# Operand stacks of an attention kernel filled by 10 transfers a round in place of 24

**Profiler page.** The page is one execution under the profiler, slowest core; times in us unless marked ns, Lnnn a source line. Parts: engine busy times, 40 slices in busy tenths (PEclk is TensorE's granted clock), DMA queues, the critical chain, the costliest instruction groups (busy, mean ns, idle before and its releaser), DMA issues. The chain is left out here.

```text
span 1478.5 us, 26463 instructions
## 1 busy us (share of the span) xinstructions
PE 1325.4 (90%) x8628; PEld 818.5 (55%) x8628; DVE 1007.7 (68%) x2231; ACT 695.0 (47%) x1330; POOL 536.1 (36%) x607
## 2 busy tenths in 40 slices
PE   6999999999984799888898989788399999999994
PEld 5999999999981223333333333222256555544442
DVE  6566666666651778988797888694267775577775
ACT  3433443344332367777686767567144444222221
POOL 2211121112103412466767676544100000377774
PEclk9999999999995799999999999899599999999997
DMA  7960000000005354361716254300278888567898
GB/s 213 407 243 1 0 0 0 0 0 0 0 2 108 68 83 89 54 138 46 142 38 125 67 90 92 62 10 6 72 280 283 283 283 279 171 189 189 185 174 93
DMA packets 99821, 168.82 MB, mean 114 GB/s; under 512 B 20143, under 2 KB 61494, under 8 KB 96534
## 3 DMA queue, kind: packets, MB, share of 16 engines
q1 hardware_dynamic: 90518, 152.18, 36.5%
q0 software_dynamic: 9216, 15.58, 7.0%
HBM read 95.97 MB, written 74.97 MB: 116 GB/s over the span
## 5 line engine op out<-in xcount | busy, mean ns | idle before, releaser
L1197 DVE TENSOR_REDUCE nm<-ps_m 128x1 f32<-128x512 f32 x512 | 328.4, 682 | 83.3 <-PE ps_m L754 80.6
L937 ACT ACTIVATE ex<-ps_e 128x512 f32<-128x512 f32 x512 | 288.3, 597 | 121.4 <-PE ps_e L769 119.1
L754 PE MATMUL ps_m<-stack 96*128 96x512 bf16 x512 | 200.9, 397 | 48.1 <-DVE nm L1197 29.5
L1779 POOL DMA_INDIRECT got<-expert_out,idx x144 | 142.6, 990 | 260.5 <-DMA expert_out<-yt 216.9
L769 PE MATMUL ps_e<-stack 98*128 98x512 bf16 x512 | 197.3, 387 | 13.5 <-ACT ex L937 10.8
L209 PE MATMUL y<-conv_w,X 128*128 (+1 forms) x1536 | 183.1, 276 | 0.0
L209 PE MATMUL y<-conv_w,hidden 128*128 (+1 forms) x1536 | 182.0, 275 | 0.0
L209 PEld LDWEIGHTS y<-conv_w,X 128*128 128x128 f32 x1536 | 177.9, 193 | 0.0
L161 POOL TENSOR_TENSOR X<-X,gb 128x512 f32<-128x512 f32 x64 | 66.4, 1038 | 306.0 <-PE y L209 306.0
L209 PEld LDWEIGHTS y<-conv_w,hidden 128*128 128x128 f32 x1536 | 176.6, 192 | 0.0
L1064 POOL DMA_INDIRECT dispatched<-R,sidx x144 | 142.2, 987 | 62.1 <-issue 52.0
(11 more groups left out here) (208 smaller groups left out, 1966.7 us busy)
## 6 DMA issues: line engine op xcount, KB each, us to landing
dispatched<-zrow SPq DMA_DIRECT2D x48, 512.0 KB, 5.8
stack<-parts_scratch SPq DMA_DIRECT2D x192, 128.0 KB, 6.1
rows<-dispatched SPq DMA_DIRECT2D x32, 768.0 KB, 5.2
expert_out<-yt SPq DMA_DIRECT2D x32, 768.0 KB, 3.8
gates_spread<-dense_gates SPq DMA_DIRECT2D x128, 128.0 KB, 3.6
parts_scratch<-parts SPq DMA_DIRECT2D x32, 384.0 KB, 2.8
wgu<-in_experts_gu SPq DMA_DIRECT2D x64, 128.0 KB, 2.0
wdn<-in_experts_down SPq DMA_DIRECT2D x64, 64.0 KB, 1.8
```

The lines of the kernel that those rows point to most:

```text
L754: pe.matmul(ps_m[M_BANK[u]][:], stack[par][2 * mp_][0:KT, h, q * P:(q + 1) * P], stack[par][2 * mp_ + 1][0:KT, h, :], start=True, stop=Tru ...
L937: act.activation(ex[:, 4 * (c % 2) + u % 4, :], ps_e[u % 2][:], ACT.Exp, scale=float(HD) ** -0.5).then_inc(exp_done, 1)
L1197: dve.tensor_reduce(nm[:, g % 2, u:u + 1], ps_m[M_BANK[u]][:], AX.X, ALU.max, negate=True).then_inc(max_ready, 1)
L1779: pool.indirect_dma_start(got[m % NG][:, k, :], None, dram["rows_y"], bass.IndirectOffsetOnAxis(ap=idx[:, m, k:k + 1], axis=0)).then_inc(g ...
```

**Old kernel.**

| what | us |
|---|---|
| median of three executions | 1477.38 |
| the profiled execution | 1480.27 |
| span of its profile | 1478.5 |
| TensorE busy | 1325.4 |
| VectorE busy | 1007.7 |
| ScalarE busy | 695.0 |
| GpSimd busy | 536.1 |
| first attention product begins at | 477.08 |
| last attention product begins at | 1030.8 |

**Computes.**

```python
q1 = heads(x @ Q1_w.T)
k1 = heads(x @ K1_w.T + K1_b)
q2 = heads(x @ Q2_w.T)
k2 = heads(x @ K2_w.T + K2_b)
a1 = softmax(einsum('bhqd,bhkd->bhqk', q1, k1) / scale)
a2 = softmax(einsum('bhqd,bhkd->bhqk', q2, k2) / scale)
attn = a1 - lam * a2
```

**Modification.** The six terms are put in another order, so that terms that stand together use parts that can be read by one transfer. For the keys the three parts are stored in another order as well (middle part last: `PLACE` says where each part goes). `STACK_LOADS` lists the transfers of a q stack (two) and of a k stack (three): first term, number of terms, stored parts. A source can be repeated (a broadcast) or strided over the parts. The semaphore counts follow. Each product of parts that was summed before is summed now.

```diff
-Q_PART = (0, 0, 1, 1, 0, 2)
-K_PART = (0, 1, 0, 1, 2, 0)
+Q_PART = (0, 1, 0, 1, 0, 2)
+K_PART = (0, 0, 1, 1, 2, 0)
+PLACE = ((0, 1, 2), (1, 2, 0))
+STACK_LOADS = (((0, 4, (0, 1, 0, 1)), (4, 2, (0, 2))),
+               ((0, 2, (1, 1)), (2, 2, (2, 2)), (4, 2, (0, 1))))
...
             def load_stack(b, j, par):
...
-                for k in range(TERMS):
-                    part = (Q_PART, K_PART)[j % 2][k]
-                    sp.dma_start(stack[par][j][k * HD:(k + 1) * HD],
-                                 dram["parts"][j, part].rearrange("(d h) t -> d h t", h=HEADS)
+                image = dram["parts"][j].rearrange("a (d h) t -> (a d) (h t)", h=HEADS)
+                for k, count, spans in STACK_LOADS[j % 2]:
+                    src = image[spans[0] * HD:(spans[0] + 1) * HD]
+                    if len(spans) == 2 and spans[0] == spans[1]:
+                        src = src.unsqueeze(0).to_broadcast([2, HD, HEADS * S])
+                    elif len(spans) == 2:
+                        src = dram["parts"][j].rearrange("a (d h) t -> a d (h t)", h=HEADS)[
+                            spans[0]:spans[1] + 1:spans[1] - spans[0]]
+                    elif len(spans) == 4:
+                        src = image[0:2 * HD].unsqueeze(0).to_broadcast([2, 2 * HD, HEADS * S])
+                    sp.dma_start(stack[par][j][k * HD:(k + count) * HD].rearrange("p h t -> p (h t)"), src
                                  ).then_inc(loaded[j], 16)
...
-                                pe.wait_ge(loaded[j], 16 * TERMS * (t + 1))
+                                pe.wait_ge(loaded[j], 16 * len(STACK_LOADS[j % 2]) * (t + 1))
...
-                act.activation(parts[:, j % 2, 0, :], psC[:], f, **bias).then_inc(hi_ready, 1)
+                act.activation(parts[:, j % 2, PLACE[j % 2][0], :], psC[:], f, **bias).then_inc(hi_ready, 1)
```

More of the change, by code:

```diff
@@ L624, in keep_parts @@
                 if not (isinstance(b, int) and b == 0):
-                    sp.wait_ge(loaded[j], 16 * TERMS * b).then_inc(sp_passed, 1)
+                    sp.wait_ge(loaded[j], 16 * len(STACK_LOADS[j % 2]) * b).then_inc(sp_passed, 1)
                 sp.dma_start(dram["parts"][j].rearrange("a p t -> p a t"), parts[:, j % 2]).then_inc(stored[j], 16)
@@ L904, in middle @@
                 act.wait_ge(rest_ready, n + 1)
-                act.activation(parts[:, j % 2, 1, :], rest[:], ACT.Copy).then_inc(mid_ready, 1)
+                act.activation(parts[:, j % 2, PLACE[j % 2][1], :], rest[:], ACT.Copy).then_inc(mid_ready, 1)
             def values(b, par):
@@ L1017, in take_rest @@
                 pool.wait_ge(parts_ready, 4 * b + j).then_inc(pool_passed, 1)
-                pool.tensor_tensor(rest[:], q32[:], parts[:, j % 2, 0, :], ALU.subtract).then_inc(rest_ready, 1)
+                pool.tensor_tensor(rest[:], q32[:], parts[:, j % 2, PLACE[j % 2][0], :], ALU.subtract).then_inc(rest_ready, 1)
             def low(b, j):
                 pool.wait_ge(mid_ready, 4 * b + j + 1).then_inc(pool_passed, 1)
-                pool.tensor_tensor(parts[:, j % 2, 2, :], rest[:], parts[:, j % 2, 1, :], ALU.subtract
+                pool.tensor_tensor(parts[:, j % 2, PLACE[j % 2][2], :], rest[:], parts[:, j % 2, PLACE[j % 2][1], :], ALU.subtract
                                    ).then_inc(parts_ready, 1)
@@ L1154, in take_rest @@
                     dve.wait_ge(parts_ready, n)
-                dve.tensor_tensor(rest[:], q32[:], parts[:, j % 2, 0, :], ALU.subtract).then_inc(rest_ready, 1)
+                dve.tensor_tensor(rest[:], q32[:], parts[:, j % 2, PLACE[j % 2][0], :], ALU.subtract).then_inc(rest_ready, 1)
             def first():
```

**Forecast.** It took a ring of TensorE, VectorE and ScalarE to bound the steady attention rounds, with only the loads at the stage's start exposed: 1.5 us from each of two waits, 1477.4 - 3 = 1474.4 us, range 1470.0 to 1478.5.

**Effect.** Change in run time: +21.0%.

The changed kernel takes 1788.13 us (median of four, 1781.21 to 1791.9), the kernel before beside it 1477.29: a ratio of 1.2098, 95% interval 1.2059 to 1.2136, so 310.8 us or 21% slower. Its profile has a span of 1787.3 us.

A forecast was written before the change was run, and what follows sets the result against it.

The forecast's parts named there:

- Bytes and instructions stay the same: Stack loads: still 24 x 128 KB a round, the same six products, no engine instruction added or dropped; 24 issues become 10.
- Between the rounds the loads have slack, so nothing is won or lost there: Steady attention rounds: TensorE idles only 13.9 us for stack loads, so the shorter issue train there is worth nothing.
- the two start waits: Start of the attention stage: TensorE's first product waits 8.30 us for stacks 0 and 1, then 5.6 us for 2 and 3.
- The 174.3 us of idle time before VectorE's maxima: Attention stage: TensorE's first products stood idle 174.3 us for VectorE's maxima, against 13.9 us for the stack loads.
- The gain is 3 us from shorter issue, 4.4 us at most: Start of the attention stage: 1.5 us from each of two waits; DMA idle time after 477 caps it at 4.4 us.
- If wider transfers spread better, up to 7 us come back: Loads before the attention stage: if wider transfers spread better over the engines, 210 GB/s rises and up to 7 us return.
- The way to a slower time: Repeated or strided wide transfers use fewer DMA engines or move slower: start waits grow about 4 us, 1481 us; slower, chance 0.10.
- the start alone: The slower case counted a loss only in the two waits at the attention stage's start, about 4 us.

**Why the prediction was wrong.**

The main cause of the outcome: of the ten wide transfers a round, eight ran on 2 of the 16 DMA engines, because their source's outermost dimension is the 2 terms that are put together. The DMA share during loads fell from about 1.0 to 0.13, and the loads of a round, which had fitted behind other work, took 70 us (36 for stacks 0 and 1, then 34 for stacks 2 and 3), while a round grew from 66.5 to 106.4 us. TensorE's idle time before the first products on the stacks rose from 48.1 to 323.2 us; 250.4 of it are 14 waits, two a round, that I read as waits for stacks, since the trace names no releaser. What shows it: with the sources turned so that the 16 features are outermost (12 transfers of two terms each, repeated and strided as before) the kernel took 1458.85 us; with the kernel before and its 24 narrow transfers, but 2 outermost in each, 1768.01 (one execution); with 4 outermost, 1533.38. The new order of the terms alone took 1476.95 us against 1477.61.

By this the trace bears out a rule of the Trainium skill, "DMA: Bandwidth & Descriptors", section "Why a DMA increments its semaphore by 16 and not by 1": the number of DMA engines is the largest up to 16 that divides the slowest dimension of source and destination alike, where dimensions of size 1 don't count. The counts of small packets in the queue, taken as one for each engine of a transfer, agree to the last one in the other eight kernels.

The steps, one by one:

- *Bytes and instructions stay the same.* Right: 152.18 and 152.16 MB over the queue, 512 products of each kind. The order of the terms is free, as the run with it alone showed.
- *Between the rounds the loads have slack, so nothing is won or lost there.* This is the step that failed. That TensorE's products waited for the stacks only twice (13.9 us) holds for loads at the rates of before. I carried the slack over to the new transfers and did not ask how much of it a slower transfer would use up. It was small: with 4 outermost and 107 GB/s it was already overdrawn, by seven unnamed waits, one a round, of 46.9 us together (one of 2.5 us in the kernel before), beside 11 us more in the two start waits. The 174.3 us of idle time before VectorE's maxima, set against the 13.9, was a misreading as well: 144.9 of it stood before weight loads and 29.5 before the products, where the 13.9 counts products alone.
- *The gain is 3 us from shorter issue, 4.4 us at most.* The sum counted issues and took for granted that a wide transfer runs on all the engines on which a narrow one did. No row spoke for that: the share of 1.04 during the fill was that of sources with 16 rows outermost. Nor did that share mean that nothing more could be had: the kernel with the features outermost moved 266 GB/s in the same 14 us at a share of 1.00, against 210. No run changed the number of issues alone, so the 3 us stay unmeasured. In the changed kernel the issue got longer too: three k loads took 12.71 us, behind a queue that was held up.
- *If wider transfers spread better, up to 7 us come back.* Right for the fill: where transfers of two terms did run on 16 engines, 32 partitions were filled at 217 GB/s and 16 partitions at 131, and the fill was 7.4 us shorter. But that kernel was 18.8 us faster in all. The other 14 us of the profiled span came behind the fill, where the prediction put nothing.
- *The way to a slower time: fewer engines for repeated or strided sources, both start waits up by 4 us, 1481 us.* The cause was named as the unlikely case and was what happened, but it was sized by the start alone and without a count of engines. The two start waits grew by 35.8 us (13.9 to 49.7), and the other rounds, left out of that sentence, lost far more (the 250.4 us above). Two engines at the rate per engine of the fill (210/16 = 13 GB/s) would have been 120 us of loads a round for 3.1 MB; even at the 26 GB/s that they reached it is some 60. Either number, set beside a round of 66 us, refutes "the start alone". A chance of 0.10 and 1481 us were both far too mild.

The changed kernel was slower than the one with 2 outermost in all 24 transfers, though fewer of its bytes go over two engines. Its 512 KB transfer moved at 35 GB/s where others on two engines had 53. With the terms put in another order, so that this transfer went from partitions 0-63 to 32-95 and the 256 KB ones to the places left, the kernel took 1720.27 us in place of 1788.13; same sizes, sources and engine counts. The 256 KB transfers kept their 53 to 55 GB/s. So the place is the cause and not the repeated read. That the two engines then write partitions 32 apart fits, but no row names the partition an engine writes. The Trainium skill, "SBUF — State Buffer", section "Door 1: The DMA port swizzle", has a rule for it: two partitions 32 apart go through the same port if both lie below 64, but through different ports if one lies below 64 and the other at 64 or above. By that rule the trace agrees, with 35 GB/s at partitions 0-63 and 49 to 51 at 32-95.

**What to carry to other kernels.**

- A transfer that is put together of several needs its outermost dimension looked at, in source and destination: here a repeat or a stride that puts a 2 in front cut it to 2 of 16 DMA engines (53 GB/s in place of 131 to 217). Put the dimension that is a multiple of 16 in front, if need be by interleaving what is loaded in both operands.
- DMA share low while compute waits is the sign of it: the 0.13 here, with loads in flight, was two engines, not a queue without work.
- Slack is a number. Before a change to transfers is called free, divide the bytes of a round by the worst rate it may get, and set that against the round.

**What the runs showed of the hardware.**

- Two DMA engines moved 53 to 55 GB/s, four 107, sixteen 131 into 16 partitions and 217 into 32: 26 to 28 GB/s an engine with two or four, 8 with sixteen into 16 partitions. What holds the sixteen up is not shown. A cost of some 1 us for each transfer on sixteen engines would fit the 131 GB/s (128 KB each), but in the tower of the kernel before, transfers of 192 KB into 128 partitions moved at 291 GB/s (16 to 18 us, share 1.23), 0.7 us each. By the Trainium skill, "SBUF — State Buffer", section "Door 1: The DMA port swizzle", 16 partitions in a row are on 4 ports and 32 on 8; with its 27.2 GB/s for a port that is an estimate of 109 and 218 GB/s. The 217 measured agrees, and the 131 lies 20% above it.
- A share of 1.0 is not a rate: the kernel before had all engines "busy" at 131 GB/s (share 1.07).
- Two engines moved a 512 KB transfer at 34 to 35 GB/s or at 49 to 51, by the destination's partitions.
- TensorE's granted clock fell to 0.50 (1.2 GHz) in the long waits of the changed kernel, as in the window from 604 to 620 us, in which it did nothing, and came back to 1.00 (2.4 GHz) once work had gone on again: 0.50 from 624 to 628, when TensorE was busy all the time, and 0.97 from 628 to 632. Its first products on the stacks took 416 ns in the mean in place of 397, 10 us over the 512 of them; all of TensorE's busy time grew by 25.6 us (1325.4 to 1351.0), a small part of the 311.
